# Six products of zeros added ahead of TensorE's wait for the masked residual, in every memory step of a conv, memory, attention and scan kernel

### What does this kernel compute?

```python
def _mlp(params, h):
    for w1, w2 in params:
        h = h + gelu(h @ w1) @ w2
    return h

def assoc_loss(p, k, v):
    return mean((_mlp(p, k) - v) ** 2)

def step(carry, x_t):                       # 16 steps, in sequence
    params, mom = carry
    k, v = l2norm(x_t @ Wk), x_t @ Wv       # lr, forget, eta: means of sigmoids of x_t @ w
    g = grad(assoc_loss)(params, k, v)      # one for each of 8 batches
    mom = eta * mom - lr * g
    params = params * (1 - forget) + mom
    return (params, mom)

out = _mlp(mean(params over the batches), q)
```

### What does the change do?

Between the two waits, each step queues six bfloat16 products whose two operands are zeros, 128x128 weights and 512 columns. They are added to PSUM bank 3 (`start=False`), the bank that holds the momentum of the first weights, and so leave it as it is. Nothing else is edited; no wait is added or taken away.

```diff
                 pe.wait_ge(sem("z1_kept"), t + 1)
+                for _ in range(6):
+                    pe.matmul(ps[:, 3, :], zero_bf[:, 0:P], zero_bf[:, :], start=False, stop=False, skip_group_check=True)
 
                 pe.wait_ge(sem("r_ready"), t + 1)
                 per_pair(4, 2 * P, wd[:, 2, :], rbd).then_inc(sem("du1_done"), 1)
```

### What did one profiled run look like?

The page is one execution under the profiler, slowest core; times in us unless marked ns, Lnnn a source line. Parts: engine busy times, 40 slices in busy tenths (PEclk is TensorE's granted clock), DMA queues, the critical chain, the costliest instruction groups (busy, mean ns, idle before and its releaser), DMA issues.

```text
span 461.6 us, 6712 instructions
## 1 busy us (share of the span) xinstructions
PE 389.5 (84%) x2311; PEld 294.2 (64%) x2311; DVE 314.3 (68%) x557; ACT 145.9 (32%) x371; POOL 165.0 (36%) x212
## 2 busy tenths in 40 slices
PE   8888989889889889889889889889889857697564
PEld 3343778788678778778678778778763336342413
DVE  2356467676686676675775685685765778959994
ACT  2025543142242242241341341340414216258401
POOL 8000065153263263262362462461500004617721
PEclk9899798787797797796887797795889999997857
DMA  6000000000000000000000000000000000000001
GB/s 271 0 0 2 0 1 0 0 0 0 0 0 0 0 0 0 0 0 0 0 0 0 0 0 0 0 0 0 0 0 1 1 1 0 2 0 2 0 0 45
DMA packets 874, 3.78 MB, mean 8 GB/s; under 512 B 96, under 2 KB 96, under 8 KB 864
## 3 DMA queue, kind: packets, MB, share of 16 engines
q1 hardware_dynamic: 864, 3.65, 2.0%
HBM read 3.13 MB, written 0.52 MB: 8 GB/s over the span
## 4 chain that ended last, share of the span: by engine, by line
PE 58%; DVE 25%; issue 9%; ACT 7%; DVEq 0%; POOL 0%; ACTq 0%; POOLq 0%
PE ps L1074 14%; PE ps L1093 12%; PE ps L1083 6%; PE ps L1172 5%; DVE z_s L732 4%; PE ps L1098 3%; PE ps L975 3%; PE ps L1160 2%; PE ps L1010 2%; PE ps L1080 2%; DVE rb L926 2%; PE ps L955 1%; DVE arena_att L841 1%; DVE arena_att L912 1%; PE ps L1208 1%
## 5 line engine op out<-in xcount | busy, mean ns | idle before, releaser
L308 POOL COPY k_now<-kbd 128x128 f32 x16 | 4.7, 291 | 181.5 <-PE ps L1172 133.8
L317 POOL TENSOR_TENSOR arena_mem<-arena_mem,keep_now 128x512 f32<-128x512 f32 x48 | 50.3, 1062 | 8.5 <-DVE arena_mem L753 8.4
L1074 PE MATMUL ps<-rbd,arena_mem 128*128 128x32 f32 x128 | 22.4, 327 | 29.9 <-DVE rbd L771 29.9
L1093 PE MATMUL ps<-arena_mem,u_tok 128*128 128x256 f32 x128 | 43.6, 449 | 0.0
L1074 PEld LDWEIGHTS ps<-rbd,arena_mem 128*128 128x128 f32 x128 | 20.8, 246 | 33.2 <-issue 33.2
L955 PE MATMUL ps<-zero 128*128 128x512 bf16 x140 | 36.0, 404 | 5.5 <-DVE uf L861 2.5
L444 ACT ACTIVATE act_u<-ps 128x128 f32<-128x128 f32 x32 | 8.9, 278 | 91.0 <-PE ps L1098 90.7
L753 DVE TENSOR_TENSOR arena_mem<-ps,arena_mem 128x512 f32<-128x512 f32 x48 | 33.1, 689 | 3.3 <-PE ps L1093 1.6
L712 DVE TENSOR_TENSOR ps<-ps,eta_e 128x512 f32<-128x512 f32 x48 | 33.1, 690 | 1.4 <-PE ps L1064 1.4
L479 ACT ACTIVATE dz_tok<-ps 128x256 f32<-128x256 f32 x16 | 6.1, 384 | 85.2 <-PE ps L1083 85.2
L1074 PE MATMUL ps<-act_u,arena_mem 128*128 128x32 f32 x256 | 31.3, 266 | 0.0
(11 more groups left out here) (284 smaller groups left out, 880.7 us busy)
## 6 DMA issues: line engine op xcount, KB each, us to landing
const_sb<-const SPq DMA_DIRECT2D x1, 963.5 KB, 5.3
param_sb<-param SPq DMA_DIRECT2D x1, 809.5 KB, 8.3
arena_conv<-band SPq DMA_DIRECT2D x1, 768.0 KB, 6.8
xs_sb<-xs SPq DMA_DIRECT2D x1, 512.0 KB, 3.5
out<-xh SPq DMA_DIRECT2D x2, 256.0 KB, 2.1
```

Source lines behind the costliest of these rows:

```text
L317: pool.tensor_tensor(qe[:, m, :].rearrange("p (b d) -> p b d", b=8), we[:, m, :].rearrange("p (b d) -> p b d", b=8), keep_now[:, 0:8].unsq ...
L1074: mm = pe.matmul(ps[:, bank, col + 32 * j:col + 32 * j + 32], w[:, P * j:P * j + P], x[:, 32 * j:32 * j + 32], start=start, stop=True, ski ...
L1093: return pe.matmul(ps[:, m, cols], left, right[:, cols], start=False, stop=False, skip_group_check=True)
```

### How fast was the old version?

| what | value |
|---|---|
| times of three runs | 464.62, 464.7 and 893.03 us, median 464.7 |
| span of the profiled execution, first to last instruction | 461.6 us |
| TensorE busy with products | 389.5 us, 84% of the span |
| VectorE, ScalarE, GpSimd busy | 314.3, 145.9, 165.0 us |
| mean granted TensorE clock | 0.830 of full speed |
| the 16 memory steps, first z0 to the last gradient | 58.39 to 340.16 us, 281.77 us |

### What was expected?

The 16 memory steps bound the kernel, their second part by TensorE at half clock after a wait for VectorE. 461.6 - 50 + 12 = 423.6 us of span, with 3.1 us more 427 us; range 412 to 442 us.

### What happened to the run time?

Run time went down by 7.9%.

The changed kernel takes 428.0 us (median of four runs, 423.7 to 428.3) against 464.7 us: a ratio of 0.921, 95% interval 0.916 to 0.926. The forecast was 427 us.

What follows compares the result with a forecast made beforehand.

Steps and rivals of the forecast that it cites:

- second part of a step: From du1 to the next z0, 9.23 us at mean clock 0.63; forecast 6.4 us if the clock stays up.
- the pause: TensorE's wait for the masked residual between the turns of w20 and du1, 1.87 us a step, with VectorE late.
- the first part: From z0 to du1 in each step, 8.08 us, all at full clock; expected to stay at 8.1 us.
- The cost of the zeros: Six products before du1 take 1.36 us at full clock or 2.7 us at half; expected hidden, 0.4 us to spare.
- A step that keeps its clock: A memory step without a fall takes 8.08 + 6.4 = 14.5 us; 16 of them save 50 us.
- A step that loses it again: A step whose clock still falls after du1 began takes 1.5 us more; eight such falls give back 12 us.
- the thin stretch of du1 and dh1: After the zeros, 0.4 us of idling, then 16 MATMUL instructions of 32 columns with a wait between; the clock might fall.
- Half of the steps: Expected share of memory steps whose clock still falls: eight falls, 421 to 433 us for six to twelve, chance 0.57.
- The fourth rival: Zeros run at half clock in the wait for the residual, 2.7 us, du1 0.8 us late: 478 us, chance 0.04.
- what lies outside the span: Median of the runs minus the profiled execution's span, 3.1 us, added to 423.6 us to give 427 us.

Runs made afterwards that it cites:

- slivers: The change's six zeros replaced in the wait for the residual by 7 float32 products of zeros, 14 MATMUL instructions of 2 columns: 465.3 us, ratio 0.989.
- the six more zeros: Against the changed kernel, eight products of zeros in each wait for the residual instead of six, and six more ahead of the loop: 414.7 us, ratio 0.895.
- narrow ones in the pause: The change's six zeros replaced by 7 float32 products of zeros, 14 MATMUL instructions of 32 columns: 457.4 us, ratio 0.990.

### Why was the prediction right?

**What bounds the steps.** The prediction held that the second part of a step is TensorE at half clock, and that the pause is VectorE's. Both stood: the first part stayed (7.98 us against 8.08), the second shrank from 9.23 to 6.49 us where the clock stayed up, and 14 slivers that fill the pause with hardly any columns gave nothing.

**The cost of the zeros.** Predicted 1.36 us at most, hidden with 0.4 us to spare; the trace has them 0.216 us apart and 0.48 us of idling behind them. Behind z0, where there is no pause, the same six cost 1.25 us a step.

**A step that keeps its clock.** Predicted 8.08 + 6.4 = 14.5 us, measured 7.98 + 6.49 = 14.47 us. The range for the second part, 6.18 to 6.6 us, held.

**A step that loses it again.** Predicted 1.5 us each, measured 15.90 - 14.47 = 1.43 us. The fall comes 2.4 to 3.0 us after du1 began, at the end of dh1 or just behind it; the thin stretch of du1 and dh1 that the prediction named lies right ahead of it. Half of the steps was a guess, eight; it was six of 15.

**What the prediction lacked.** The first step. The fourth rival, zeros at half clock, was given 0.04 for the whole loop, and it came true in one step: the clock had fallen at 53.88 us, ahead of the loop, and the narrow products of the first part didn't raise it. The zeros then ran at half speed and TensorE was late for the residual (rows of the changed kernel's first step, from its timeline):

```profile
66.65 2.77 PE L1141 MATMUL ps<-zero 128*128 128x512 bf16 x6
69.21 1.75 PE L1074 MATMUL ps<-rbd,arena_mem 128*128 128x32 f32 x8
```

The rival had the 2.7 us of the zeros right and its price wrong: it made du1 0.8 us late, and du1 was 3.14 us late, because the whole first part ran at half speed (14.07 us in place of 7.98). That step took 24.07 - 14.47 = 9.6 us more than one at full clock. Most of this isn't a price of the zeros. They held du1 back by 69.21 - 66.65 = 2.56 us; the other 7 us are the step's own work at half clock, which a kernel without zeros would have paid too had it entered the loop so (an estimate from these rows; no trace of the kernel before shows it).

The sum as it came out: 16 steps at 14.47 would save 281.77 - 231.52 = 50.25 us (predicted 50); six falls give back 6 x 1.43 = 8.6 us (predicted 12) and the first step 9.6 us (predicted 0): 32.1 us in the steps, where 38 were forecast. Two things outside the steps made up for it, and neither is a merit of the forecast. The changed kernel's execution was 3.3 us faster ahead of the loop, where nothing was changed: it had 1.3 us of low clock there, the one before 9.5 us. And 3.1 us were added for what lies outside the span, where it is 1.8 us (428.14 against 426.3). The 3.1 us compared a median with the span of another execution; wherever one run's time and span are both on record, the kernel before has 1.8 or 1.9 us too. So the total is nearer than its terms, and that is luck: the falls and the first step were off by 3 and 10 us in opposite directions, and what was left was covered by these two.

The first step and the lead ahead of the loop go together. In the ten profiled executions the loop begins at 55.1 to 55.4 us in five, and there the first step takes 20.9 to 24.6 us; in four it begins at 58.3 to 58.4 us, with a first step of 14.9 to 16.3 us; the tenth has the six more zeros. An execution of the first sort is ahead of the others by 3 us and then meets the loop in a low stretch. The profiled execution of the kernel before is of the second sort. So is the one with four zeros, which has the same nine and six steps as the change and enters the loop as the kernel before did:

```profile
58.37:300.29 241.92, 226.03 (x1697) 191.34 (x1696) 191.03 (x367) 82.68 (x288) 117.79 (x174) 0.95 0.00 0
```

Its steps save 281.77 - 241.92 = 39.9 us, near the 38 forecast, and its run took 423.6 us. The fastest run of the changed kernel, 423.7 us, may be of this sort too; it left no trace, so this is argued, not shown.

### What carries over to other kernels?

Where TensorE waits for another engine in the middle of narrow products, look at the granted clock behind the wait, not only at the wait: here a pause of 1.9 us, harmless by itself, was followed by work at half clock that took 2.7 us or more longer than at full clock, in every step but the first. Wide products of zeros, as many as end with the pause, bought that back with no cost in a step (eight of them: ratio 0.896), while zeros where TensorE had no pause were a loss, and narrow ones in the pause no clear gain. Count steps by their length and clock before averaging: the time of this loop is a count of a few fixed lengths.

### What did the runs show of the hardware that was not expected?

- du1 began 0.15 us after the residual was written in the two kernels with nothing in the pause, and 0.06 us after it behind zeros, narrow products and slivers alike, where these were done in time. That is the 0.1 us by which the first part got shorter. A short idle time is not the reason: behind two zeros TensorE idled for 1.34 us, and du1 still began after 0.06 us. What makes the difference isn't shown.
- A low clock lasted where the same work holds a high one. In the changed kernel's first step the clock stayed at 0.50 through narrow products, turns and six zeros at half speed, 23.89 us in all, and rose only among the gradients, though TensorE was never idle in the step; the first parts of the later steps do the same work at 1.00. With ten zeros the first step's clock rose earlier, at 68.67 us, while the zeros ran.
- The busy share of TensorE told nothing of the clock: 98% busy in a step of slivers at a mean clock of 0.80, and 96% (13.91 of 14.47 us) in a step of the changed kernel at 1.00.
